# ReLU results as 16-bit integers, shared copies of the transposed residuals, other casts on VectorE, and more unread products on TensorE

### What is the reference?

```
x = x + xattn(layernorm(x), ctx)      # BitNet linears: ternary weights, int8 activations
x = x + ffn(layernorm(x))             # top-1 routing over 8 experts, with a capacity

# the end of xattn, the part that the change touches
i_scale = max(max(abs(h)), 1e-08) / 127
h  = relu(linear(concat(fused, avg_img), W_f1) + b_f1)       # 512 wide
qx = clip(round(h / i_scale), -128, 127)                     # one scale for all tokens
y  = (qx @ qW_f2.T) * (w_scale * i_scale) + b_f2

# routing
logits = layernorm(x) @ router_w.T
top1_idx, top1_prob = argmax, max of softmax(logits)
# of each expert, the 1280 tokens of the highest top1_prob (ties in token order) are kept;
# the others go to expert 0
out = relu(tokens @ W1[e] + b1[e]) @ W2[e] + b2[e]           # e of the token
```

### What does the change do?

- `u`, ReLU's output, becomes int16 (half the bytes of the same two buffers); VectorE's step L1464, an add and a subtract of 12582912, becomes a copy from int16 to bf16.
- Of the 16 copies of transposed residuals, those of odd groups go from ScalarE to VectorE, between the statistics of the group and the next work; their semaphore is split in two, one for each engine. The last, of group 15, comes behind the statistics of groups 14 and 15.
- `by_vector(k)` becomes k % 8 == 3 in place of 7.
- Unread products into bank 7: 16 behind the transposes of the logits, 6 behind each of the eight levels, 6 behind the spread of the thresholds, 12 behind the first pair of prefix products.

```
-        u = [v[:, :].bitcast(F32).rearrange("p (c n) -> p c n", c=NC) for v in (tok_b, xqT)]
+        u = [v[:, 0:NC * 2 * GT].bitcast(I16).rearrange("p (c n) -> p c n", c=NC) for v in (tok_b, xqT)]
...
-        s_x2c = sem("x1T_copied")
+        s_x2c = [sem(f"x1T_or_logits_copied{n}") for n in range(2)]
...
-            return k % 8 == 7
+            return k % 8 == 3
...
@@ ScalarE
             def x1T_out(i):
                 act.wait_ge(s_x2t, i + 1)
                 wait(act, s_lt, i - 1)
-                act.copy(xsT[i % 2], bank(2 + i % 2)).then_inc(s_x2c, 1)
+                act.copy(xsT[0], bank(2)).then_inc(s_x2c[0], 1)
...
                     relu(h + 1, 2)
                     relu(h + 1, 3)
-                if h >= 1:
-                    x1T_out(2 * h - 1)
...
-            act.copy(route(9), bank(4)).then_inc(s_ltc, 1)
+            act.copy(route(9), bank(4)).then_inc(s_x2c[0], 1)
@@ TensorE
             def turn_x1(i):
                 pe.wait_ge(s_x1, i + 1)
-                wait(pe, s_x2c, i - 1)
+                wait(pe, s_x2c[i % 2], i // 2)
...
             def logits(i):
-                pe.wait_ge(s_x2c, i + 1)
+                pe.wait_ge(s_x2c[i % 2], i // 2 + 1)
...
             m.then_inc(s_lg, 1)
+            keep_busy(16, bank(7))
             pe.wait_ge(s_v, 1)
...
             for k in range(LEVELS):
                 count_up(k, WAYS - 1)
+                keep_busy(6, bank(7))
             count_up(LEVELS, 4)
             pe.wait_ge(s_thr, 1)
             pe.matmul(bank(4, NX), ones[0:NX, :], thr_row[:, :], start=True, stop=True).then_inc(s_thr_s, 1)
+            keep_busy(6, bank(7))
...
             pe.matmul(bank(6), not_before_b[:, :], ties, start=True, stop=True).then_inc(s_ps, 1)
+            keep_busy(12, bank(7))
             pe.wait_ge(s_ms, 2)
@@ VectorE
-                    m = dve.tensor_scalar(hq[h % 2][:, cs, :], u[h % 2][:, cs, :], MAGIC, MAGIC, ALU.add, ALU.subtract)
+                    m = dve.tensor_copy(hq[h % 2][:, cs, :], u[h % 2][:, cs, :])
...
+            def x1T_out(i):
+                dve.wait_ge(s_x2t, i + 1)
+                wait(dve, s_lt, i - 1)
+                dve.tensor_copy(xsT[1], bank(3)).then_inc(s_x2c[1], 1)
...
                         half_statistics(i - 1)
+                        if i % 2 == 0 and i < G:
+                            x1T_out(i - 1)
...
+            x1T_out(G - 1)
             for piece in small:
                 piece()
             inverse_deviation(B // SC - 1)
```

More of the change, by code:

```diff
@@ L345, in xattn_moe @@
         s_x2t = sem("x1_transposed")
-        s_x2c = sem("x1T_copied")
+        s_x2c = [sem(f"x1T_or_logits_copied{n}") for n in range(2)]
         s_lt = sem("logitsT_ready")
-        s_ltc = sem("logitsT_copied")
         s_rw = sem("router_centred")
```

7 lines of the change are left out of this document (4 added, 3 removed).

### What did one profiled run look like?

The page is one execution under the profiler, slowest core; times in us unless marked ns, Lnnn a source line. Parts: engine busy times, 40 slices in busy tenths (PEclk is TensorE's granted clock), DMA queues, the critical chain, the costliest instruction groups (busy, mean ns, idle before and its releaser), DMA issues.

```text
span 543.3 us, 10418 instructions
## 1 busy us (share of the span) xinstructions
PE 378.2 (70%) x2861; PEld 307.1 (57%) x2861; DVE 377.3 (69%) x941; ACT 353.1 (65%) x827; POOL 197.7 (36%) x276
## 2 busy tenths in 40 slices
PE   0370418999999889957876322233999999998940
PEld 0230005689999744426553222032999999998940
DVE  2999998478888869967898788796355555444520
ACT  1589987687878549949983443052677777776720
POOL 7300093244444300000000000003777777777774
PEclk9999999999999969978989555568799999999985
DMA  9920000000000000000336950002767666665511
GB/s 216 246 71 1 1 0 0 2 1 2 0 0 0 1 1 1 0 0 1 80 79 121 256 129 0 1 1 83 226 224 230 224 226 223 216 233 198 201 54 34
DMA packets 45137, 48.67 MB, mean 90 GB/s; under 512 B 10232, under 2 KB 32800, under 8 KB 45088
## 3 DMA queue, kind: packets, MB, share of 16 engines
q1 hardware_dynamic: 39728, 38.59, 24.0%
q0 software_dynamic: 4096, 8.46, 5.9%
q10 hardware_dynamic: 1264, 1.03, 0.7%
HBM read 16.20 MB, written 8.45 MB: 45 GB/s over the span
## 4 chain that ended last, share of the span: by engine, by line
PE 48%; DVE 23%; ACT 15%; DMA 5%; issue 4%; POOL 3%; SPq 0%; DVEq 0%; POOLq 0%; ACTq 0%
PE psum L1138 11%; PE psum L1147 10%; PE psum L956 6%; PE psum L972 5%; DVE big L1546 4%; PE psum L964 2%; ACT xqT L759 2%; POOL out L594 2%; DMA keys<-in_ctx 2%; ACT tok_b L759 2%; ACT big L662 2%; DMA out<-xall,src_of 2%; DVE xqT L1628 2%; DVE part L1322 2%; ACT big L619 1%
## 5 line engine op out<-in xcount | busy, mean ns | idle before, releaser
L587 POOL DMA_INDIRECT xall<-token_rows,src_of x64 | 61.7, 964 | 202.7 <-DVE slot_of L1675 183.5
L828 ACT ACTIVATE xqT<-psum,feat 128x128 f32<-128x128 f32 x284 | 81.0, 368 | 32.6 <-PE psum L1138 30.7
L1138 PE MATMUL psum<-xqT,feat 128*128 128x128 f32 x568 | 77.3, 281 | 0.0
L1147 PE MATMUL psum<-keys,xqT 128*128 x568 | 75.7, 277 | 0.3 <-issue 0.2
L1138 PEld LDWEIGHTS psum<-xqT,feat 128*128 128x128 f32 x568 | 71.4, 198 | 0.0
L594 POOL DMA_INDIRECT out<-xall,src_of x64 | 62.9, 983 | 19.5 <-issue 11.0
L1147 PEld LDWEIGHTS psum<-keys,xqT 128*128 128x128 f32 x568 | 68.9, 192 | 1.3 <-issue 0.9
L1703 DVE TENSOR_TENSOR xqT<-psum,feat 128x128 f32<-128x128 f32 x71 | 20.7, 292 | 52.2 <-PE psum L1147 51.7
L561 POOL TENSOR_TENSOR qb<-qb,arec 128x308 f32<-128x308 f32 x32 | 21.8, 699 | 64.6 <-DVE arec L1380 64.6
L972 PE MATMUL psum<-probT,keys 78*128 78x128 f32 x256 | 35.3, 285 | 1.8 <-ACT probT L724 1.8
L1697 DVE TENSOR_SCALAR xqT<-xall 128x128 f32 x71 | 25.8, 363 | 12.1 <-DMA xall<-token_rows,src_of 11.1
(11 more groups left out here) (301 smaller groups left out, 933.9 us busy)
## 6 DMA issues: line engine op xcount, KB each, us to landing
feat<-keys SPq DMA_DIRECT2D x71, 322.0 KB
token_rows<-xall SPq DMA_DIRECT2D x4, 1040.0 KB, 8.1
xall<-in_x SPq DMA_DIRECT2D x8, 512.0 KB, 7.3
keys<-in_L_ffn_W SPq DMA_DIRECT2D x1, 2048.0 KB, 13.2
keys<-in_L_ffn_W SPq DMA_DIRECT2D x8, 256.0 KB, 7.5
keys<-in_ctx SPq DMA_DIRECT2D x4, 462.0 KB, 6.8
xall<-token_rows,src_of POOLq DMA_INDIRECT x64
out<-xall,src_of POOLq DMA_INDIRECT x64, 2.3
```

The costliest lines, as they stand in the source:

```text
L587: pool.indirect_dma_start(xring[:, t % RING, :], None, rows, bass.IndirectOffsetOnAxis(ap=src_of[:, t:t + 1], axis=0)).then_inc(s_g[t % TU ...
L828: m = act.activation(hT[a % DEPTH][:, P * c:P * c + P], bank(2 + a % 2)[:, P * c:P * c + P], ACT.Relu, bias=w_now[a % AHEAD][:, FF + c:FF ...
L1138: m = pe.matmul(bank(2 + a % 2)[:, P * c:P * c + P], w_now[a % AHEAD][:, P * c:P * c + P], gT[a % DEPTH], start=True, stop=True)
L1147: m = pe.matmul(bank(4 + a % 2, E), hT[a % DEPTH][:, P * c:P * c + P], w2s[:, bass.ds(e, 1), c, :].rearrange("p e d -> p (e d)"), start=(c ...
```

### What were the times without the change?

| what | before |
|---|---|
| median of 3 runs | 544.47 us (543.8 to 544.93) |
| the profiled execution | 545.08 us |
| its span in the trace | 543.3 us |
| busy: TensorE, VectorE, ScalarE, GpSimd | 70%, 69%, 65%, 36% of the span |
| mean granted clock of TensorE | 0.893 |
| share of the chain that ended last | TensorE 48%, VectorE 23%, ScalarE 15%, DMA 5%, issue 4%, GpSimd 3% |

### Faster or slower?

The edit saved 1.2% of the run time.

| | before | changed |
|---|---|---|
| median (range) | 544.13 us (543.45 to 544.93), 4 runs | 538.07 us (536.88 to 538.67), 4 runs |
| ratio, 95% interval | | 0.9876 [0.9858, 0.9894] |
| the profiled execution | 545.08 us | 537.88 us |
| its span, mean granted clock | 543.3 us, 0.893 | 536.1 us, 0.919 |

What follows compares the result with a forecast made beforehand. GpSimd's indirect DMAs were taken as the limit from 374.4 us on, so only savings ahead count. Terms of -0.9, -3.3 and -2.6 sum to -6.8 us, giving 538.0 us, range 535.8 to 541.0.

Steps and rivals of the forecast that it cites:

- Part 1: Integer casts of the hidden products: moving VectorE's four casts ends the stage sooner, -0.9 us (bounds -0.3 to -1.2).
- Its three steps: Cast stage: ScalarE does cast 31 from 231.0 to 231.1; last maximum at 232.2; TensorE stalls about 1 us on cast 3.
- Part 2: ReLU stage: 16-bit ReLU output, cheaper conversion and eight copies moved to VectorE, -3.3 us (bounds -2.4 to -4.1).
- ScalarE stays the pace: ReLU stage, per half step after the change: ScalarE 5.0 us, above VectorE's 4.6 plus 0.7 every other time and TensorE's 4.5.
- Part 3: Key transposes, threshold search and masks: unread products keep TensorE's clock up, -2.6 us (bounds 0 to -4.2).
- 1.3, less a cold first level or two: Threshold search: a warm clock saves 0.15 us in each of nine levels, except one or two slow ones at the start.
- The premise on the clock: Threshold search: the clock, once up, was expected to stay up, as in the one-hot products; the start got even odds.
- 0.55 + 0.4: Masks: savings in us on VectorE's two waits, 1.86 and 1.55 us, for 512-column products at a warm clock.
- The clock that doesn't stay up: Rival in the search: the clock falls despite unread products, leaving parts 1 and 2 alone, -4.2, 540.3 us; chance 0.16.
- The slow 16-bit copy: Rival in the ReLU stage: the 16-bit copy takes 2.29 us like the 32-bit conversion, VectorE bounds, 543.5 us; chance 0.06.
- the one-per-cycle copy: Rival at L1464: the integer-to-bf16 copy gets one element a cycle, 4.4 us each, 557 us in all; chance 0.04.
- a clock that is up from the first transpose: Rival of more than the sum, with no dip in the ReLU stage either: -8.3 to -9, 535.7 us; chance 0.12.

Runs made afterwards that it cites:

- Experiment 11: The changed kernel run once more without any edit, in a later group of runs: 538.37 us, ratio 0.9875 to the kernel before.
- Experiment 10: The kernel before plus only unread products, 28 behind the logits, 8 a level, 6 and 12 in the masks: 542.16 us, ratio 0.9951.
- experiment 3: The changed kernel, 16-bit ReLU kept, with all 16 copies of transposed residuals on ScalarE: 539.25 us, ratio 0.9895 to the kernel before.
- experiment 4: The changed kernel with float32 ReLU results and the 2.29 us conversion back, copies still shared: 543.85 us, ratio 0.9989 to the kernel before.
- experiment 1: The changed kernel without its 82 unread products in search and masks: 540.33 us, ratio 0.9917 to the kernel before.
- experiment 2: The changed kernel with VectorE's casts back at k = 7, 15, 23, 31: 539.71 us, ratio 0.9900 to the kernel before.
- experiment 7: The changed kernel with 28 unread products behind the logits and 8 a level in place of 16 and 6: 536.50 us, ratio 0.9856.
- experiment 9: The changed kernel with 28 unread products behind the logits, 8 a level, 3 behind the last level, 8 behind the thresholds' spread: 536.45 us, ratio 0.9844.

### Why was the prediction right?

**What bounds the kernel.** As put: the 162.4 us of GpSimd's queue did not change and everything ahead of it counted one to one. The first gather was forecast near 367.5 and came at 367.09, 0.89 of that owed to the attention's clock.

**Part 1, -0.9.** Right to a few hundredths: -0.94 in the pair of traces, and +0.94 when undone. Its three steps stand in the timeline: cast 31 starts on ScalarE at 230.18; the last maximum follows; TensorE stalls for 1.11 us at 208.26, on VectorE's cast 3. Counted from the maximum over the attention output, TensorE's last L1019 starts at 33.82 in place of 33.72, the 0.1 by which the stalls were not to cancel, and the last maximum moved from 36.71 to 35.77.

**Part 2, -3.3.** Right in size, with its two alternatives: 3.1 with both dips of the clock and 3.6 with one less. The trace of before has dips at 249 to 253 us (0.61) and 281 to 285 (0.63); that of the changed kernel keeps the first (0.73) and has 1.00 in the second place, and the gain is 3.60. Two more traces say what the dips are worth. Experiment 11, the changed kernel again, has 1.00 from 240 to 290 us and takes 52.44, no less than the trace with the first dip, so that one costs it nothing. Experiment 10, with the ReLU stage of before, has two dips too, the second at 267 to 271 us, and takes 55.43:

```profile
251.00:254.00 3.00, 3.00 (x14) 1.77 (x13) 3.00 (x7) 3.00 (x5) 0.00 (x0) 0.51 0.00 0
267.00:271.00 4.00, 3.65 (x22) 2.84 (x23) 3.64 (x12) 4.00 (x6) 0.00 (x0) 0.57 0.77 135
```

So the edits bring 3.0 to 3.6, and the 0.6 between seems to go with where the second dip of the kernel before falls, not with the number of dips. With one trace of each that is not shown. The terms one by one: the copy was put at 1.23 and takes 1.225 us; two ReLUs still take 2.37; ScalarE's last wait for the variance was to lose 0.6 and went from 1.07 to 0.49; the last ReLU was to be over 3.3 us sooner and is, counted from the quantising scale, 3.24 sooner (41.62 for 44.86), by these rows of the timeline and the earlier trace rows:

```profile
237.03 2.37 ACT L758 ACTIVATE tok_b<-keys,h_bias,h_scale 128x1024 int16<-128x1024 int16 x2 [5.80 <-DVE h_scale L1457]
...
270.97 0.21 ACT L763 ACTIVATE tmp<-tmp 128x16 f32<-128x16 f32 x1 [0.49 <-DVE tmp L1211]
276.08 2.37 ACT L758 ACTIVATE xqT<-big,h_bias,h_scale 128x1024 int16<-128x1024 int16 x2
...
289.28 0.69 DVE L1533 TENSOR_REDUCE t<-psum 128x64 f32<-128x512 f32 x1 [0.34 <-PE psum L1067]
```

What the text did not say is how the gain is shared between the two edits. Experiments 3 and 4 say it: 2.86 for the 16-bit ReLU, 0.74 for the copies on top of it, and a loss of 2.5 to 3.3 for the copies without it. The statement that ScalarE stays the pace holds for experiment 3; for the changed kernel no run shows it, since ScalarE works 43.3 of 52 us there and TensorE 45.2.

The Trainium skill, VectorE: DVE Perf Modes, The perf-mode tier table, has the packed rate for a 16-bit tensor_copy; the measured 1225 ns agrees with the estimate of 1.23 us from it, for an integer source too. What it says of a PSUM source also agrees: VectorE's copy of 512 32-bit elements takes 674 ns, nearly as long as its 694 ns for 1024 of them from SBUF.

**Part 3, -2.6.** Here a term was mis-sized: it is 2.0 by the mean of five traces, 1.84 in this one, 2.3 and 2.0 by the times of experiment 1. The step that failed is "1.3, less a cold first level or two". The premise on the clock was too mild: it fell before the first level and stayed down for five levels in one trace and for three in another. The price of a warm level was too low in turn, 0.15 against 0.21 measured, the wait falling from 0.63 to 0.43 us; its upper bound, the 0.18 between the two transposes, was too low as well. Four warm levels of 0.21 come to 0.83 of the 0.91 that the search gained; the forecast had 1.3 from nine of 0.15. The transposes were given even odds and 0.35: they were slow in the profiled execution (7.60), fast in the repeat (7.14, so 0.45 when they are). The masks were put at 0.55 + 0.4 and brought 0.70 + 0.24; in three of the other four traces with these counts (experiments 2, 3 and 11) the clock is down at the first scan, and they bring 0 + 0.63. That six products hide even at the slow clock was right in the search (4.02 a level with and without them).

The Trainium skill, TensorE: Matmul & The Clock Gate, Single matmul latency, has a nearly clock-independent latency, by which the weight loads would be most of a level's gain, an estimate of 0.12 us. The page states it for a bf16 product, and the sums of counts are 32-bit, so the two don't conflict; but the rule could not be carried over, and the measured 0.21 stands.

**The sum.** -6.8 was forecast, the three parts brought -6.4 in the traces, and the medians differ by 6.1. With the mean for part 3 the sum is -0.94 - 3.60 - 2.0 = -6.5, and with experiment 10's ReLU stage for that of before -5.9. So the total was close because two terms were right to 0.3 and the third was 0.6 too high. That the median of 538.07 hits the 538.0 to 0.1 is luck: the sum was 0.7 us too large by the medians, of which the rounding up of 537.7 took back 0.3 and the kernel before, with 544.13 in place of 544.47 as the median, another 0.34. In the same way the profiled execution's 537.88 looks close to the 538.3 because of 0.9 us of the attention's clock that had nothing to do with it.

**The rivals.** The clock that doesn't stay up was half true: down for a half of the search, up for the rest. The slow 16-bit copy and the one-per-cycle copy are out by the row of L1464. Of the gain beyond the sum, a clock that is up from the first transpose, the changed kernel shows nothing, but experiment 7 is it, by other counts of products, and its 536.5 is near the 535.7 of that rival.

**Open.** What decides when the clock rises. In the first trace TensorE was busy 17.67 of 19 us at 0.50 without a rise, in experiment 7 it held 1.00 with 20.30 of 34. No run here separates what the products are from when they stand, and the same counts gave different courses (experiments 7 and 9, the changed kernel and 11).

### What carries over to other kernels?

When an engine sits on the path with both a conversion and copies, make the conversion cheap first: the same move of eight copies cost 2.5 to 3.3 us with a 2.29 us conversion beside it and brought 0.74 with a 1.23 us one. Fillers for TensorE's clock are safe where they fit at the slow clock, and here they had to be tuned by a trace of each count: 28 ahead and 8 a level took 1.6 to 1.9 us more off this kernel by its times than 16 and 6 (0.9 to 1.3 by the traces), although 8 overrun a slow level by 0.1 to 0.24 us, while 9 in the masks, where 6 fit, cost 0.73, as much as the warm clock brings there (0.70). Before crediting a change with the difference of two traces, subtract what differs ahead of its first instruction: here 0.9 of 7.3 us.

### What did the runs show of the hardware that was not expected?

- TensorE at 0.50 with 93% of its time covered by instructions in the records (17.67 of 19 us), for 19 us, and at 1.00 for 34 us with 60% (20.30). The same product starts every 0.42 us at the slow clock (nine in 4.02 us, the last of them 0.63 long) and every 0.22 at the fast one, so the share busy says little of how much was asked of the engine.
- VectorE's copy of int16 from SBUF to bf16 runs at 1225 ns for 4096 elements and 427 for 1024, 0.26 ns an element, as forecast, for an integer source too: half the slope of the two-operation step from 32 bits that it replaces. No run separates the type from the operation.
- The width of ScalarE's output made no difference: 1234 ns to 32 bits, 1229 to 16, for 1024 elements.
- A sum of counts, one 32-bit product of 7 columns, takes 0.39 us at 2.4 GHz and 0.59 at 1.2.
